# Unread products on TensorE in the norms, ahead of the first stacks and between the first scores

**Trace summary.** One profiled execution on the slowest core, in us unless ns is written; L12 is line 12 of the kernel. 1 busy time (PEld: TensorE's weight loads), 2 busy tenths in 40 slices (PEclk: granted clock), 3 DMA queues, 4 the chain that ended last, 5 costly groups with the idle time before them and its releaser, 6 DMA issues. The chain is left out here.

```text
span 1085.7 us, 15255 instructions
## 1 busy us (share of the span) xinstructions
PE 760.2 (70%) x5245; PEld 449.5 (41%) x5254; DVE 610.7 (56%) x1552; ACT 481.0 (44%) x718; POOL 334.9 (31%) x639
## 2 busy tenths in 40 slices
PE   3588837796327779899987888853568886727760
PEld 1344424534213337577763222241244433526660
DVE  4787367502775554411137788367768645646773
ACT  3267613210129955333313577732236672308661
POOL 4367446000132112000004132020135652247563
PEclk9589969699659999799996799995568998858975
DMA  8221000000000000101101030000011200316732
GB/s 310 59 72 47 2 1 1 1 0 1 0 0 2 1 1 1 40 30 39 39 10 53 14 109 2 1 1 0 1 51 48 79 2 1 107 45 164 185 106 75
DMA packets 30245, 46.04 MB, mean 42 GB/s; under 512 B 3804, under 2 KB 19932, under 8 KB 29824
## 3 DMA queue, kind: packets, MB, share of 16 engines
q1 hardware_dynamic: 28192, 41.09, 12.0%
q0 software_dynamic: 1984, 4.07, 1.9%
HBM read 34.98 MB, written 10.16 MB: 42 GB/s over the span
## 5 line engine op out<-in xcount | busy, mean ns | idle before, releaser
L1387 DVE TENSOR_REDUCE l_attn_maxes<-psum 128x1 f32<-128x512 f32 (+2 forms) x320 | 183.4, 629 | 53.3 <-PE psum L1228 35.4
L1303 ACT ACTIVATE l_attn_probs<-psum 128x1024 f32<-128x1024 f32 (+1 forms) x192 | 149.4, 817 | 60.4 <-PE psum L1243 59.9
L1224 PE MATMUL psum<-heads_kT,heads_qT 64*128 64x512 bf16 (+3 forms) x384 | 108.4, 373 | 24.5 <-DVE l_attn_maxes L1387 11.1
L139 POOL TENSOR_TENSOR rstd<-var_eps,minus_half 128x4 f32<-128x4 f32 x24 | 24.6, 1026 | 277.9 <-DVE var_eps L125 277.9
L1261 PE MATMUL psum<-l_attn_probs,l_attn_v_now 128*32 128x512 f32 (+3 forms) x768 | 85.8, 520 | 7.6 <-POOL l_attn_probs L1141 5.7
L147 PE MATMUL psum<-constants,x_normed 128*128 128x128 f32 x96 | 30.3, 453 | 84.6 <-DVE x_normed L130 84.3
L1243 PE MATMUL psum<-l_attn_q2T,heads_kT 64*128 64x512 bf16 (+3 forms) x384 | 70.2, 349 | 8.7 <-ACT l_attn_q2T L1343 4.2
L157 ACT COPY x_normed_T<-psum 128x512 f32<-128x512 f32 x24 | 14.1, 586 | 129.5 <-PE psum L147 129.5
L2224 DVE SCALAR_TENSOR_TENSOR l_ffn_acc<-psum,l_ffn_gates,l_ffn_acc 128x128 f32<-128x128 f32 x64 | 18.0, 344 | 92.9 <-PE psum L2207 92.9
L1141 POOL TENSOR_SCALAR_AFFINE_SELECT l_attn_probs<-l_attn_probs 128x256 f32<-128x256 f32 x128 | 50.9, 408 | 59.2 <-ACT l_attn_probs L1303 58.1
L2216 ACT ACTIVATE l_ffn_hT<-psum 128x1024 f32<-128x1024 f32 x32 | 32.7, 1023 | 67.9 <-PE psum L2194 67.9
(11 more groups left out here) (359 smaller groups left out, 1635.8 us busy)
## 6 DMA issues: line engine op xcount, KB each, us to landing
l_ffn_w_up<-in_l_up SPq DMA_DIRECT2D x31, 256.0 KB
l_ffn_w<-in_l_w SPq DMA_DIRECT2D x16, 256.0 KB, 2.6
l_ffn_w_down<-in_l_down SPq DMA_DIRECT2D x31, 129.0 KB, 3.2
l_attn_stacks<-l_attn_split SPq DMA_DIRECT2D x18, 192.0 KB, 2.9
heads_qT<-l_attn_stacks SPq DMA_DIRECT2D x18, 192.0 KB
heads_kT<-l_attn_stacks SPq DMA_DIRECT2D x18, 192.0 KB
l_attn_stacks<-l_attn_split SPq DMA_DIRECT2D x18, 128.0 KB, 2.5
constants<-in_consts SPq DMA_DIRECT2D x1, 1782.0 KB, 7.9
```

What stands on the lines that cost most here:

```text
L1224: last = pe.matmul(out, heads_of(qT, g, h // 2, half)[:, qt * P:(qt + 1) * P], heads_of(kT, g, h // 2, half)[:, 0:width], start=True, stop ...
L1303: act.activation(probs[(g * TPB + kt) % 3][:, 2 * pair:2 * pair + 2, q_from:SEQ], core.psum[:, b0:b0 + 2, 0:SEQ - q_from], ACT.Exp, scale= ...
L1387: dve.tensor_reduce(maxes[g % 2][:, qt, heads[0]:heads[-1] + 1:2], ring_bank(item)[:, 0:len(heads) * width].rearrange("p (h w) -> p h w", ...
```

**Timings so far.**

| | before |
|---|---|
| median of 3 executions | 1090.12 us (1087.93 to 1090.15) |
| profiled execution | 1087.44 us |
| its span | 1085.7 us |
| TensorE products busy | 760.2 us (70%) |
| VectorE busy | 610.7 us (56%) |
| ScalarE busy | 481.0 us (44%) |
| GpSimd busy | 334.9 us (31%) |
| mean granted TensorE clock | 0.834 |

**Reference program.**

```python
def _layernorm(x, axis=-1, eps=1e-05):
    m = jnp.mean(x, axis=axis, keepdims=True)
    v = jnp.var(x, axis=axis, keepdims=True)
    return (x - m) / jnp.sqrt(v + eps)
...
    x = x + _L0_attn_ref(_layernorm(x, axis=-1), ...)    # 16 heads of 8; softmax, causal
    x = x + _L0_xattn_ref(_layernorm(x, axis=-1), ctx_768, ...)
    x = x + _L0_ffn_ref(_layernorm(x, axis=-1), ...)
    x = x + _L1_attn_ref(_layernorm(x, axis=-1), ...)    # squared scores, no softmax
...
    x = x + _L2_attn_ref(_layernorm(x, axis=-1), ...)    # softmax, not causal
...
    x = x + _L3_attn_ref(_layernorm(x, axis=-1), ...)    # rotary, softmax, causal
...
def _L2_attn_ref(x, mask, Wq, Wk, Wv, Wout):
    q = (x @ Wq).reshape(n, s, H, DH)
    k = (x @ Wk).reshape(n, s, H, DH)
    v = (x @ Wv).reshape(n, s, H, DH)
    attn = jnp.einsum('nqhd,nkhd->nqkh', q, k) * scale
    attn = jax.nn.softmax(attn, axis=-2)
    z = jnp.einsum('nqkh,nkhd->nqhd', attn, v).reshape(n, s, d)
    return x + jnp.einsum('nqd,de->nqe', z, Wout)
```

**Modification.** A new function runs products of the identity with 256 columns of a float32 constant into a bank of PSUM; nothing reads them. Six run at the start of TensorE's part of each of the twelve norms. In the three softmax attentions eight run between the turn of the second pair's queries and keys (`turn(pe, 1)`) and the first stacks' transposes, and one runs after each score block of the first group. A wait for all evacuations of the projections stands ahead of those scores.

```diff
+def keep_busy(core, pe, n, bank=7):
+
+    for _ in range(n):
+        pe.matmul(core.bank[bank][:, 0:BANK // 2], core.ident, core.rope_cos[:, 0:BANK // 2], start=True, stop=True)
+
+
 def norm_tensor(core, pe):
     xn, xnT_ps = core.sig("ln_xn"), core.sig("ln_xnT_ps")
+    keep_busy(core, pe, 6)
     for t in range(TILES):
         pe.wait_ge(xn.handle, xn.at(t + 1))
...
                 norm_tensor(core, pe)
                 project(pe)
                 turn(pe, 1)
+                keep_busy(core, pe, 8)
                 first_T(pe)
+                pe.wait_ge(evac.handle, evac.at(2 * TILES))
                 for i in range(S):
                     scores(pe, 0, i)
+                    keep_busy(core, pe, 1, 3)
                 second_T(pe)
```

**Forecast.** TensorE waits where the change acts, then runs at half clock; dummies buy clock with work. Norms -6 us, layers 0 and 3 even, layer 2 -4 sum to -10: 1080 us, between 1066 and 1094.

**After the run.** The kernel became slower: 1116.86 us as the median of four runs (1102.78 to 1123.69) against 1089.03 us for the kernel before. The profiled execution took 1115.61 us, and its span is 1113.9 us, 28.2 more than before.

The account below looks back on a forecast made before the run.

Parts of the forecast that it names:

- The price between scores: Softmax attentions' first groups: a dummy adds 0.43 us to each of 12 or 16 blocks, up to 2 us more per layer.
- The clock behind the first group: Softmax attentions: the 13 to 19 us behind the dummies run at full clock instead of half, worth 4 to 8 us.
- The products ahead of the first stacks: Before the first stacks' transposes: some 2 to 4 us late in layers 0 and 3, about 1 in layer 2.
- The norms: Twelve norms: transposes about 1.4 us late, projection behind at full clock; -1 us in nine, +1 in three: -6.
- The way to the other side: Clock rises only after the dummies: each norm loses 2 us, each first group 6, near 1105 us; slower overall 0.21.
- A row misread: Projections: 384 float32 columns take 0.34 + 0.30 = 0.64 us at full clock.
- the price in a dense row: Each unread product: one dummy of 256 columns takes 0.43 us at full clock and 0.85 at half.

**Why the prediction was wrong.**

**Main cause.** The 40 unread products between the first groups' score blocks cost more than the whole loss: with them taken out and all else kept the kernel took 1077.97 us instead of 1115.61, and with them and the added wait alone put into the kernel before it took 1133.66 instead of 1087.52. TensorE runs them in order between two score blocks, and VectorE, which set the pace of those blocks, waits for it: in layer 2 for 0.99 us of each 1.69.

**The price between scores: wrong, and this is the step that failed.** The prediction said that a product adds 0.43 us to blocks that VectorE paces at about 0.6, and booked up to 2 us per layer. The three first groups grew by 4.8, 15.3 and 11.6 us. Three things went wrong. First, its own 0.43 us on 12 or 16 blocks makes 5.2 or 6.9 us; it booked 2 without saying where the rest would hide, and nothing hid it. In layer 0, where the granted clock stood at 1.00 during the first group, blocks came 0.95 to 1.07 us apart (four of the unread products start at 44.08, 45.04, 45.99, 46.94), and the group took 10.9 us instead of 6.1, which is 0.44 more for each step. Second, the product was priced at full clock, but in layers 2 and 3 the clock fell to half soon after the scores began (in layer 2 the first unread product takes 0.78 us and the next 1.22; in layer 3 the granted clock is 0.99 from 823 to 825 us and 0.50 from 825 to 841), so even in a dense row it would cost 0.85 us. Third, it was priced as if in a dense row of its kind: between scores at half clock it costs 1.09 us a block in layer 2, and 0.55 is left when it has 64 columns instead of 256.

**The clock behind the first group: wrong.** The prediction counted 4 to 8 us back per layer, since the 13 to 19 us behind would run at full clock. They did not. In layer 2 the granted clock averaged 0.52 while the scores and unread products kept TensorE busy for 25.33 of 25.4 us, and 0.67 over the next 20 us. From the last maximum of the first group to the end of the sublayer the mean granted clock was 0.88, 0.92 and 0.90 in layers 0, 2 and 3 before the change and 0.88, 0.91 and 0.90 with it, and the stretch went from 107.0 to 109.7 us in layer 0, from 113.9 to 116.3 in layer 2 and from 92.4 to 92.9 in layer 3: nothing was given back. What was assumed, that work in TensorE's queue keeps the clock up, held in the norms and in layer 0's first group, and not in the first groups of layers 2 and 3. Why the clock stays at half in that mixture was not settled.

**The products ahead of the first stacks: too dear in the forecast.** They were put at 2 to 4 us late in layers 0 and 3 and about 1 in layer 2. The kernel with the products in the norms and ahead of the first stacks took 1077.97 us, the one with those in the norms alone 1078.18. Between these two the first maximum came, from the start of its sublayer, only 0.4 us later in layer 0 and 0.9 in layer 3, and 0.3 earlier in layer 2.

**The norms: right in direction, somewhat small, and partly by luck.** The forecast was -6 us, from products that take some 4.3 us in a norm and make its transposes 1.4 us late; the products in the norms alone gave 1087.52 - 1078.18 = 9.3. The delay was too dear in six of the twelve norms, where the clock still stood at full, the six products took 2.9 us and the transposes started as early as before; in the other six the transposes started 4.0 to 5.3 us after the statistics. In the profiled executions eight sublayers became 0.6 to 2.8 us shorter and layer 2's self-attention 2.7 us longer. An example of the return is the first projection of layer 0's cross-attention, which took 1.10 us instead of 1.92. The Trainium skill, TensorE: Matmul & The Clock Gate, Part 1, says that half clock is the resting state and that activity releases it. The trace agrees for dense products: a window in a norm shows 0.50, and the projection behind it 1.00.

**The way to the other side.** The prediction named, for a slower kernel, a clock that rises only after the products, so that each norm loses 2 us and each first group 6, with less given back, ending near 1105 us. The time came out slower, but mostly not by this way: the norms won, and the first groups lost 4.8, 15.3 and 11.6 us, because VectorE had to wait for the products. Its part on the first groups came nearer than the forecast's 2 us, and nothing was given back.

**A row misread.** The prediction took 0.64 us between two weight loads for a projection at full clock. It is one of the product's two passes at half clock: the loads come 0.64 us apart up to 21.89 us, and from 22.42 on every 0.32, as the kernel before shows in its timeline (start, length, then idle before):

```profile
21.25 0.34 PEld L1166 LDWEIGHTS psum<-w_l_attn,x_normed_T 128*128 128x128 f32 x1 [0.30 <-issue]
21.89 0.34 PEld L1166 LDWEIGHTS psum<-w_l_attn,x_normed_T 128*128 128x128 f32 x1 [0.30 <-issue]
22.42 2.45 PEld L1166 LDWEIGHTS psum<-w_l_attn,x_normed_T 128*128 128x128 f32 x8 [0.20 <-issue]
```

Half the work at half the speed gave the right 0.64 by two errors that cancel, which is luck, and so the price in a dense row was right: six products took 5.3 us in layer 0's norm, 0.88 each, where 0.85 had been worked out for half clock.

**What to carry to other kernels.**

Work that only holds TensorE's clock belongs where TensorE has nothing else to do and runs densely: six products in each norm's wait gave 9.3 us here. Put between blocks that another engine paces, it comes out of that engine's time, and it must be priced at the clock and in the mixture in which it will run (in layer 2 here 1.09 us a block, not 0.43) and counted for every block. A higher mean clock (0.853 after 0.834) says nothing of the time; look at which wait ends last in the stretch.

**What the runs showed of the hardware that was not expected.**

TensorE that shows busy without a gap is not at full clock for that: with the products between scores alone, 25.50 us of 25.50 were busy in layer 2's first group at a granted clock of 0.51, with bfloat16 scores on 64 rows and float32 products on 128 in turn. Nor does this mixture always stand at half: with all of the change in place, layer 0's first group ran at 1.00 from 40.6 to 52.0 us. What decides between the two was not settled.

A quarter of the columns did not make the product between scores a quarter of its price: in layer 2, at half clock, 0.55 us a block with 64 columns after 1.09 with 256.

At the start of the kernel with the change the window view shows a granted clock of 1.00 (from 10.6 to 16.5 us) while unread products take 0.88 us each, twice the 0.42 of the dense ones in layer 2 ahead of the stacks (eight between 582.4 and 585.7). For the first microseconds the durations tell the clock, not that column.
